# Graph layer with split products: 51 of 64 tiles split, in 17 runs of three cut free of the transfers

**Profile.** How to read it: one execution, slowest core, us unless ns; L and a number is a source line. 1 busy time by engine, 2 the same in 40 slices (tenths; PEclk the granted TensorE clock), 3 DMA queues, 4 the chain that set the end, 5 groups by cost and what they waited for, 6 DMA issues and landing times.

```text
span 779.8 us, 10651 instructions
## 1 busy us (share of the span) xinstructions
PE 772.5 (99%) x2878; PEld 534.4 (69%) x2878; DVE 634.8 (81%) x703; ACT 728.1 (93%) x574; POOL 628.0 (81%) x292
## 2 busy tenths in 40 slices
PE   8999999999999999999999999999999999999998
PEld 5556677676676776767767667677676776766765
DVE  6988878888888878788787887878878788788885
ACT  4899999999999999999999999999999999999995
POOL 0249898888888888888888989888898888989886
PEclk9999999999999999999999999999999999999999
DMA  8999999999999999999999999999999999999980
GB/s 351 418 419 412 388 374 356 404 349 391 364 361 395 349 383 371 368 384 345 405 363 377 369 355 393 365 391 357 366 381 363 392 355 383 353 356 407 367 343 13
DMA packets 45113, 285.32 MB, mean 366 GB/s; under 512 B 5041, under 2 KB 5041, under 8 KB 12337
## 3 DMA queue, kind: packets, MB, share of 16 engines
q1 hardware_dynamic: 45072, 285.23, 94.4%
q10 hardware_dynamic: 32, 0.00, 0.0%
HBM read 281.02 MB, written 4.19 MB: 366 GB/s over the span
## 4 chain that ended last, share of the span: by engine, by line
PE 92%; DVE 4%; ACT 2%; DMA 1%; issue 0%; SPq 0%; POOL 0%; DVEq 0%; POOLq 0%; ACTq 0%
PE large L266 27%; PE large L273 22%; PE small L290 22%; PE small L281 22%; DMA x_sb<-x_t 1%; DVE stats L407 1%; DVE e_sb L475 1%; DVE h_sb L469 1%; ACT a_sb L386 1%; ACT lead L381 1%; ACT early_h L346 0%; POOL a_sb L211 0%; DVE square L438 0%; DVE gap L415 0%; DVE var L426 0%
## 5 line engine op out<-in xcount | busy, mean ns | idle before, releaser
L211 POOL TENSOR_TENSOR a_sb<-adj_sb,a_sb 128x1024 fp32r<-128x1024 f32 x246 | 591.3, 2407 | 103.8 <-ACT a_sb L386 101.9
L522 DVE SCALAR_TENSOR_TENSOR d_sb<-lead,adj_sb 128x1536 fp32r<-128x1536 f32 x246 | 431.8, 1755 | 119.5 <-ACT lead L381 119.5
L386 ACT ACTIVATE a_sb<-adj_sb 128x1536 fp32r<-128x1536 f32 x246 | 366.0, 1488 | 28.6 <-PE small L281 0.6
L381 ACT ACTIVATE lead<-adj_sb 128x1536 fp32r<-128x1536 f32 x246 | 353.2, 1436 | 0.3 <-DVE a_sb L526 0.3
L273 PE MATMUL large<-d_sb,e_sb 128*128 128x512 f32 x738 | 311.8, 531 | 0.2 <-DVE d_sb L522 0.2
L266 PE MATMUL large<-adj_sb,plain_h 128*128 128x512 f32 x492 | 250.8, 591 | 0.0
L273 PEld LDWEIGHTS large<-d_sb,e_sb 128*128 128x128 f32 x738 | 138.7, 188 | 130.8 <-issue 117.8
L290 PE MATMUL small<-a_sb,h_sb 128*128 128x512 f32 x738 | 210.2, 393 | 0.3 <-POOL a_sb L211 0.2
L281 PE MATMUL small<-a_sb,h_sb 128*128 128x512 f32 x738 | 209.7, 392 | 0.0
L526 DVE TENSOR_TENSOR a_sb<-adj_sb,lead 128x512 fp32r<-128x512 f32 x246 | 166.5, 677 | 0.0
L290 PEld LDWEIGHTS small<-a_sb,h_sb 128*128 128x128 f32 x738 | 138.5, 188 | 33.0 <-issue 1.1
(11 more groups left out here) (29 smaller groups left out, 93.4 us busy)
## 6 DMA issues: line engine op xcount, KB each, us to landing
adj_sb<-adj_t SPq DMA_DIRECT2D x256, 1024.0 KB, 6.1
base_sb<-h_t SPq DMA_DIRECT2D x16, 256.0 KB, 5.7
xrow_sb<-x_t SPq DMA_DIRECT2D x16, 256.0 KB, 5.9
out_t<-out_sb SPq DMA_DIRECT2D x16, 256.0 KB, 5.6
x_sb<-x_t SPq DMA_DIRECT2D x7, 512.0 KB, 13.4
x_sb<-x_t SPq DMA_DIRECT2D x2, 256.0 KB, 3.0
touch<-adj_t ACTq DMA_DIRECT2D x1, 0.2 KB, 2.5
```

Of the source, the lines that this page charges most:

```text
L211: nc.gpsimd.tensor_tensor(a2_sb[:, s, 1:N_SPLIT, :], adj_sb[:, u % RING, 1:N_SPLIT, :], a1_sb[:, s, 1:N_SPLIT, :].bitcast(F32), ALU.subtra ...
L381: nc.scalar.activation(lead[:, s * N_SPLIT:(s + 1) * N_SPLIT, :], adj_sb[:, u % RING, 0:N_SPLIT, :], ACT.Copy, scale=BELOW).then_inc(lead_ ...
L386: nc.scalar.activation(a1_sb[:, s, :, :], adj_sb[:, u % RING, 0:N_SPLIT, :], ACT.Copy, scale=BELOW).then_inc(a1_ready, 1)
L522: nc.vector.scalar_tensor_tensor(d_sb[:, s, :, :], a1, 1.0 + 1.0 / HALF, a[:, 0:N_SPLIT, :], ALU.mult, ALU.subtract).then_inc(d_ready, 1)
```

**Timings so far.**

| what | before |
|---|---|
| median time | 781.42 us |
| the profiled execution: its time, its span | 781.82 us, 779.8 us |
| TensorE matmul busy | 772.5 us, 99% |
| ScalarE busy | 728.1 us, 93% |
| VectorE busy | 634.8 us, 81% |
| GpSimd busy | 628.0 us, 81% |
| bytes moved | 285.32 MB, 366 GB/s |
| chain of waits: share on TensorE | 92% |
| granted TensorE clock | full in all 40 slices |
| in the 100 us from 340 to 440: TensorE, ScalarE, VectorE, GpSimd busy | 100.00, 96.01, 81.81, 86.20 us |
| VectorE's two sums at a block's end (L504, L511), one | 0.683, 0.692 us |
| GpSimd's addition for the base (L221), one | 1.302 us |

**Reference program.**

```python
h = jnp.maximum(_layernorm(x, axis=-1), 0.0)
return x + (1.0 - 0.1) * (adj @ h) + 0.1 * L0_gnn_h
```

**Modification.** A block's 64 tiles are no longer split three of every four, but by a list: 13 are plain, 51 are split, and the 51 are worked in 17 runs ("chunks") of three tiles that lie within three neighbours of the ring and need not lie in one unit. The plain products are put ahead of 13 of the 17 chunks; chunks 4, 8, 12 and 16 have none. In seven chunks ScalarE writes two tiles of `a1_sb` instead of three, and VectorE copies the third from PSUM. The leading products take their tiles in the order 1, 2, 0. A place of the ring is free when `a2_used` has counted the last chunk that reads it. The loops over blocks take two blocks per turn, as 17 is odd and the slots are two. The buffer of the early `h` tiles, the alignment of the transposed rows and the work on the base follow the new numbering.

```diff
-SPLIT = (3, 3)
+WIDE = 3
+PLAIN = (0, 4, 8, 12, 19, 32, 33, 34, 38, 42, 49, 53, 57)
+SPLIT = tuple(k for k in range(64) if k not in PLAIN)
+CHUNKS = len(SPLIT) // WIDE
+PLAIN_AHEAD = (1, 1, 1, 1, 0, 1, 1, 1, 0, 1, 1, 1, 0, 1, 1, 1, 0)
+COPIED = (2, 4, 6, 8, 10, 12, 14)
+BASE_AT = (11, 13)
...
 # sync: when a unit of the ring may be loaded
-                sp.wait_ge(unit_used, i * UNITS + (u - RING + 1))
+                wait_for_room(i, u)     # sp.wait_ge(a2_used, chunk(j, last_chunk(v)) + 1)
...
 # gpsimd
+                nc.gpsimd.tensor_tensor(a2_sb[:, s, 1:WIDE, :], adj_of(c, 1),
+                                        a1_sb[:, s, 1:WIDE, :].bitcast(F32), ALU.subtract).then_inc(a2_pool, 1)
+                if c == base_at:
                     nc.gpsimd.tensor_scalar(base_sb[:, :], base_sb[:, :], ALPHA, 1.0,
                                             ALU.mult, ALU.mult).then_inc(base_scaled, 1)
+                if c == base_at + 1:
                     pool.wait_ge(base_scaled, i + 1)
                     nc.gpsimd.tensor_tensor(base_sb[:, :], base_sb[:, :], xrow_sb[:, :],
                                             ALU.add).then_inc(base_summed, 1)
...
 # tensor
+                pe.wait_ge(a1_ready, chunk(i, c) + 1)
+                for t in (1, 2, 0):
+                    if t == 0 and c in COPIED:
+                        pe.wait_ge(a1_copied, copies(i, c) + 1)
+                    mm = nc.tensor.matmul(small[:, :], h1_sb[:, c * WIDE + t, :], a1_sb[:, slot(odd, c), t, :],
+                                          start=(first and t == 1), stop=False)
                 mm.then_inc(a1_used, 1)
...
+                for c in range(CHUNKS):
+                    if c == 0:
+                        pe.wait_ge(large_taken, i)
+                    for p in plains_ahead(c):
+                        plain_product(i, p)
+                    cross_products(i, odd, c)
+                    if c == 0:
+                        pe.wait_ge(out_ready, i)
+                    leading_products(i, odd, c, c == 0)
+                    trailing_products(i, odd, c)
...
-            with pe.Fori(1, BLOCKS) as i:
+            with pe.Fori(0, BLOCKS // 2 - 1) as pair:
+                whole_block(pair * 2 + 1, 1)
+                whole_block(pair * 2 + 2, 0)
+            whole_block(BLOCKS - 1, 1)
...
 # scalar
+                nc.scalar.activation(lead_of(s), adj_of(c), ACT.Copy, scale=BELOW).then_inc(lead_ready, 1)
...
+                t0 = 1 if c in COPIED else 0
+                nc.scalar.activation(a1_sb[:, s, t0:WIDE, :], adj_of(c, t0), ACT.Copy,
+                                     scale=BELOW).then_inc(a1_ready, 1)
...
 # vector
+                nc.vector.scalar_tensor_tensor(d_sb[:, s, :, :], lead_of(s).bitcast(F32), 1.0 + 1.0 / HALF, adj_of(c),
+                                               ALU.mult, ALU.subtract).then_inc(d_ready, 1)
+                if c in COPIED:
+                    if reused(i, c):
+                        dve.wait_ge(a1_used, n - SLOTS + 1)
+                    nc.vector.tensor_copy(a1_sb[:, s, 0:1, :], lead_of(s, 0, 1).bitcast(F32)).then_inc(a1_copied, 1)
+                if reused(i, c):
+                    dve.wait_ge(a2_used, n - SLOTS + 1)
+                nc.vector.tensor_tensor(a2_sb[:, s, 0:1, :], adj_of(c, 0, 1), lead_of(s, 0, 1).bitcast(F32),
+                                        ALU.subtract).then_inc(a2_dve, 1)
```

More of the change, by code:

```diff
@@ L33 @@
 TILES_U = 4
-SPLIT = (3, 3)
-TILES_G = TILES_U * len(SPLIT)
-SPLIT_G = sum(SPLIT)
+TILES_G = 8
+WIDE = 3
+RING = 8
+X_RING = 4
+PLAIN = (0, 4, 8, 12, 19, 32, 33, 34, 38, 42, 49, 53, 57)
+SPLIT = tuple(k for k in range(64) if k not in PLAIN)
+CHUNKS = len(SPLIT) // WIDE
+PLAIN_AHEAD = (1, 1, 1, 1, 0, 1, 1, 1, 0, 1, 1, 1, 0, 1, 1, 1, 0)
 FIRST = 10
-RING = 8
-EARLY = 5
-X_RING = 4
+COPIED = (2, 4, 6, 8, 10, 12, 14)
+EARLY_AT = (0, 6, 12, 19, 27, 0, 7, 13)
+EARLY = 31
+BASE_AT = (11, 13)
 SLOTS = 2
@@ L44, with first_tile, plains_ahead, last_chunk @@
 BELOW = 1.0 - 2.0 ** -13
+def first_tile(c):
+    return SPLIT[c * WIDE]
+def plains_ahead(c):
+    return range(sum(PLAIN_AHEAD[:c]), sum(PLAIN_AHEAD[:c + 1]))
+def last_chunk(u):
+    return max(min(c for c in range(CHUNKS) if k in SPLIT[c * WIDE:(c + 1) * WIDE] or
+                   k in [PLAIN[p] for n in range(c + 1) for p in plains_ahead(n)])
+               for k in range(u * TILES_U, (u + 1) * TILES_U))
 def gnn_layer(nc, adj_t, x_t, h_t, out_t):
@@ L52, in gnn_layer, with chunk, slot, reused @@
     LAPS = UNITS // RING
[L53 to L61, removed]
+    N_SPLIT = len(SPLIT)
+    SPLIT_AT = [sum(k < g * TILES_G for k in SPLIT) for g in range(GROUPS + 1)]
+    PLAIN_FIRST = first_tile(FIRST)
+    assert F == P and UNITS * TILES_U == KT == len(PLAIN) + N_SPLIT and BLOCKS * BT == KT and UNITS % RING == 0
+    assert TILES_G == 2 * TILES_U == 2 * BT and BLOCKS % 2 == 0 and N_SPLIT == CHUNKS * WIDE
+    assert all(first_tile(c) + 2 == SPLIT[c * WIDE + 2] for c in range(CHUNKS)) and sum(PLAIN_AHEAD) == len(PLAIN)
+    assert all(first_tile(c) // (RING * TILES_U) == (first_tile(c) + 2) // (RING * TILES_U) for c in range(CHUNKS))
+    def chunk(i, c):
+        return (i - 1) * CHUNKS + (CHUNKS - FIRST + c)
+    def slot(odd, c):
+        return (c + odd + FIRST) % SLOTS
+    def reused(i, c):
+        return not (isinstance(i, int) and i == 0 and c < FIRST + SLOTS)
+    def copies(i, c):
+        before = sum(n < c for n in COPIED)
+        late = sum(n >= FIRST for n in COPIED)
+        if isinstance(i, int) and i == 0:
+            return before - (len(COPIED) - late)
+        return late + (i - 1) * len(COPIED) + before
+    def unit_landed(i, u):
+        return i * (16 * LAPS) + 16 * (u // RING + 1)
     with ExitStack() as ctx:
@@ L70, in gnn_layer @@
         x_sb = sb("x_sb", [P, X_RING * TILES_G, P])
[L71 to L79, removed]
+        plain_h = sb("plain_h", [P, len(PLAIN), F])
+        h1_sb = sb("h1_sb", [P, N_SPLIT, F], F32R)
+        h2_sb = sb("h2_sb", [P, N_SPLIT, F], F32R)
+        e_sb = sb("e_sb", [P, N_SPLIT, F], F32R)
+        adj_sb = sb("adj_sb", [P, RING * TILES_U, BM])
+        early_h = sb("early_h", [P, EARLY, F])
+        a1_sb = sb("a1_sb", [P, SLOTS, WIDE, BM], F32R)
+        a2_sb = sb("a2_sb", [P, SLOTS, WIDE, BM], F32R)
+        d_sb = sb("d_sb", [P, SLOTS, WIDE, BM], F32R)
         base_sb = sb("base_sb", [P, BM])
@@ L99, in gnn_layer, with unsplit, group_of, unsplit_of @@
         small = ctx.enter_context(nc.psum_tensor("small", [P, BM], F32))
-        lead = ctx.enter_context(nc.psum_tensor("lead", [P, SLOTS * N_SPLIT, BM], F32R))
+        lead = ctx.enter_context(nc.psum_tensor("lead", [P, SLOTS * WIDE, BM], F32R))
         def rows(g, k):
-            return lead[:, g % ROWS * 2 + k // BT, k % BT * F:(k % BT + 1) * F].bitcast(F32)
+            return lead[:, (g + 1) % ROWS * 2 + k // BT, k % BT * F:(k % BT + 1) * F].bitcast(F32)
+        def unsplit(k):
+            if k in PLAIN:
+                return plain_h[:, PLAIN.index(k), :]
+            g = k // TILES_G
+            return early_h[:, EARLY_AT[g] + SPLIT.index(k) - SPLIT_AT[g], :]
+        def group_of(part, g):
+            return part[:, SPLIT_AT[g]:SPLIT_AT[g + 1], :]
+        def unsplit_of(g):
+            return early_h[:, EARLY_AT[g]:EARLY_AT[g] + SPLIT_AT[g + 1] - SPLIT_AT[g], :]
+        def adj_of(c, t0=0, t1=WIDE):
+            at = first_tile(c) % (RING * TILES_U)
+            return adj_sb[:, at + t0:at + t1, :]
+        def lead_of(s, t0=0, t1=WIDE):
+            return lead[:, s * WIDE + t0:s * WIDE + t1, :]
         begin_loaded = sem("begin_loaded")
@@ L128, in gnn_layer @@
         a2_pool = sem("a2_pool")
+        a2_used = sem("a2_used")
         d_ready = sem("d_ready")
@@ L152, in load_base, with wait_for_room @@
                 sp.dma_start(xrow_sb[:, :], x_t[group, :, half * BM:(half + 1) * BM]).then_inc(base_loaded, 16)
+            def wait_for_room(i, u):
+                j, v = (i, u - RING) if u >= RING else (i - 1, u + UNITS - RING)
+                if isinstance(j, int) and j == 0 and (v + 1) * TILES_U <= PLAIN_FIRST:
+                    sp.wait_ge(unit_used, v + 1)
+                else:
+                    sp.wait_ge(a2_used, chunk(j, last_chunk(v)) + 1)
             def store(i):
@@ L174, in load_block_unit @@
                     load_base(i, group, half)
-            with sp.Fori(0, BLOCKS // 2 - 1) as pair:
+            for u in range(UNITS):
+                load_block_unit(1, u, 0, 1)
+            with sp.Fori(1, BLOCKS // 2) as pair:
+                for u in range(UNITS):
+                    load_block_unit(pair * 2, u, pair, 0)
                 for u in range(UNITS):
                     load_block_unit(pair * 2 + 1, u, pair, 1)
[L179 to L182, removed]
             store(BLOCKS)
@@ L195, in scaled_cross_h, with trailing_parts @@
                 pool.wait_ge(e_ready, g + 1)
-                part = e_sb[:, g * SPLIT_G:(g + 1) * SPLIT_G, :]
```

(167 more changed lines are left out.)

70 lines of the change are left out of this document (17 added, 53 removed).

**Estimate beforehand.** The prediction took TensorE, busy 99% of the span, to set the pace: 781.4 us less 8.2 of TensorE work plus 1.3 for the base work gave 774.5 us, range 771.5 to 782.0, with 76% for faster by over 0.2%.

**After the run.** The kernel now needs 1.3% more time.

The changed kernel took 791.53 us (median of four runs, 790.11 to 792.28) against 781.48 us: ratio 1.0127, 95% interval 1.0109 to 1.0146, slower by 10 us. The forecast was 774.5 us.

What follows compares the result with a forecast made beforehand.

Steps and rivals of the forecast that it cites:

- TensorE's saving: TensorE, per block: three plain tiles made split save 0.51 us, from 47.2 to 46.7 us.
- The step that failed: Other engines, per block: VectorE about 45 us, ScalarE 44, GpSimd 40.9 and some 2, all under TensorE's 46.7.
- the allowance: Base work on GpSimd before a run without a plain tile: some 0.1 us of TensorE per block, 1.3 in all.
- The way to a slower kernel that I named: ScalarE's passes don't overlap: 47.5 us per block with waits, 787 us; slower by over 0.2% had 15%.
- the 8.2: TensorE over all 16 blocks: 8.2 us saved in total, at 0.51 us per block.

**Why the prediction was wrong.**

**What made it slower.** TensorE's work per block did shrink, but twice per block it waited for a result that stood in a fixed order behind other work. At the seam between two blocks it needs VectorE's sum of the large products (the cross and plain products of the block that ends), and that sum stood behind the next block's first cross part and rest, two steps that VectorE makes ahead for the next run of three split tiles. Beside the base work (GpSimd's scaling and adding of the inputs, once per block) it needs GpSimd's rest of the next run, which stood behind a 1.28 us addition. In both places the run that TensorE works through meanwhile had lost its plain tile and was 0.9 us shorter than a unit of the kernel before, so a result that had been ready in time was late. With the sum put earlier alone the kernel took 783.0 us instead of 791.5, with the addition cut to 8 of 512 columns alone 784.6, with both 776.0. Undoing the two waits thus gained 15.55 us: the whole of the 10 us by which the change was slower, and the 5.5 us of gain behind them. With nothing left out, the sum early and the runs without a plain tile moved away from the base work, it took 776.2 us, 0.67% faster than the kernel before (0.50 to 0.83%).

**TensorE's saving: right.** I had 0.51 us less per block from three tiles made split. In the trace, 13 runs with a plain tile at 2.945 us and four without at 2.05 make 46.5 us, against 47.15: 0.65 us. A split product costs 2.05 / 9 = 0.228 us and a plain one about 0.895, where I had 0.232 and 0.865.

**The step that failed:** "All fit under 46.7 us, but closely; the base work ... may cost TensorE some 0.1 us per block." The sums of work per block were near, and they fit: where TensorE no longer waits, over blocks of 46.53 us, VectorE is 94.4% busy (44 us, 45 forecast), ScalarE 95.1% (44 us, 44 forecast) and GpSimd 91.9% (43 us, 43 forecast). What such sums can't say is whether a particular result is there at the moment it is needed. By the traces the two waits cost 47.50 - 46.51 = 0.99 us per block, ten times the allowance: 0.59 at the seam, for which I had nothing, and 0.40 beside the base work, which I named and set too small. By the times of whole runs that is 8.6 and 7.0 us, where the forecast allowed 1.3 in all; 15 blocks of 0.99 us make 14.9, and some 0.9 us more lies in block 0.

The trace of the kernel before held what was needed to count the seam: ScalarE's pass, VectorE's sum that hangs on it, and TensorE's next block (start us, us):

```profile
394.18 1.43 ACT L381 ACTIVATE lead<-adj_sb 128x1536 fp32r<-128x1536 f32 x1
...
398.01 0.68 DVE L504 SCALAR_TENSOR_TENSOR base_sb<-large,base_sb 128x512 f32<-128x512 f32 x1
...
399.18 1.02 PE L266 MATMUL large<-adj_sb,plain_h 128*128 128x512 f32 x2
```

From the pass to the end of the sum is 398.69 - 394.18 = 4.51 us, and TensorE came for it after 5.00, so about half a microsecond was to spare. The change takes 0.9 us from the run in front of it. In the changed kernel the same chain again takes 4.51 us (400.81 to 405.32), and TensorE would have come for it 0.9 us earlier.

**The way to a slower kernel that I named was not it.** I feared that ScalarE's passes might not overlap (787 us). They do: one run's two passes and the next begin at 402.35, 403.74 and 405.12, 2.77 us per run for 1.49 + 1.44 us of busy time. The Trainium skill, page "Perfetto Trace Analysis", section "Optimizing Scalar/DVE Operations", says that the write acknowledgement in a profiled time overlaps with the next instruction. This trace agrees so far that each pass starts before the one ahead of it has ended, by 0.10 and 0.06 us; what overlaps it doesn't show. What was right in the fear is how little room ScalarE has: with VectorE's copies taken out and all three tiles written by ScalarE, the kernel took 799.6 us, ScalarE 98.3% busy.

**Nor was it an engine too full.** Reordering VectorE without taking off any work gained 8.6 us, and in the version that took 776.2 us with nothing left out all three engines are fuller than in the changed kernel (VectorE 94.4% for 93.8, ScalarE 95.1 for 93.5, GpSimd 91.9 for 89.9). The Trainium skill, page "Perfetto Trace Analysis", section "Optimization Strategy", would find the gaps on the engine that is to become faster and the semaphore that each waits on; that leads to both places here. The same section of the Trainium skill says that a gap that repeats can mean too little room for the next tile, too few buffers for one. At the seam that can be said too, since `large` has a single buffer, which the next block may not overwrite before VectorE has read it; no run added a second one, and changes of order alone took both gaps away.

**Block 0.** I counted its 0.5 us among the 8.2; it got longer instead. The first product of block 1 starts at 69.17 us before, at 72.96 in the changed kernel and still at 72.09 with both waits undone, which takes back 2.9 of the some 9.7 us that the 15 later blocks save. Both kernels stop in block 0 until VectorE, busy with the last group of `h`, delivers a cross part (57.42 and 57.80 us). The kernel before fills most of that time with a plain product, begun at 56.19; in the changed kernel the run that waits is one without, and TensorE sits idle for 2.52 us. After that the new order has five runs of three left and the old one four units. This is read from the traces; with a plain product put ahead of that run the idle time fell to 1.56 us, but block 1 began no earlier (73.03 us), so what the stop costs stays open.

**What to carry to other kernels.**

When a bound engine is made faster in some places only, don't stop at the sums of the other engines' work per loop: walk each hand-over (the loop's seam, any work done once per turn) and compare the moment when the result is ready with the new moment when it is needed. A stretch that is shortened by more than the slack of the chain beside it gives gain back as a wait, and once in every turn. The remedy may cost nothing: put the instruction that releases the bound engine ahead of those that only feed it later, and place the shortened stretches away from the seam and from the once-per-turn work. Try the place: with one short run moved from the base work to two runs before the block's end, the kernel lost 3.3 us against leaving it there (786.2 against 783.0, both with the sum early). Count the idle time start to start, since here the list of waits showed 8.8 us where the blocks were 15 x 0.99 = 14.9 us longer.

**What the runs showed of the hardware.**

In block 0 of the changed kernel the granted clock of TensorE fell after an idle stretch. The rows below give the stretch from 57.8 to 61.5 us: its length, the busy time of TensorE, its weight loads, VectorE, ScalarE and GpSimd, then the granted clock, the DMA share and GB/s. The first is of the changed kernel, the second of the one with both waits undone (the sum early and the addition cut to 8 columns):

```profile
57.80:61.50 3.70, 3.70 (x9) 2.97 (x10) 3.70 (x5) 2.22 (x2) 3.70 (x2) 0.54 0.97 405
```

```profile
57.80:61.50 3.70, 2.68 (x10) 1.91 (x11) 3.70 (x5) 2.21 (x3) 3.62 (x3) 1.00 1.01 418
```

In both, TensorE had just waited 2.5 us for VectorE (2.52 and 2.51 us). In the first the clock stood near its lower level of 1.2 GHz when the work went on (0.54 of 2.4), in the second it stayed full. The run of nine split products behind the wait took 61.53 - 57.80 = 3.73 us in the first and 61.22 - 58.61 = 2.61 in the second, where it also waited for GpSimd (0.21 us at 60.45), so the lower clock cost about 1 us, once.

One and the same kernel shows both. Of ten runs with the sum put early alone, six had a mean granted clock of 0.997 or 0.998 and took 783.10 us on average, and four had 1.000 and took 782.63: some 0.5 us. In the trace of one of the six the wait was 2.50 us, the clock was still full from 58.7 to 59.5 us, 0.50 from 60.5 to 63.0 and full again from 64.3.
